# Group sums of one channel half on TensorE, and ScalarE's first statistics pass moved ahead of a filter rounding

## The chip, the cores and the metric

The kernel runs on the 8 cores of one Trainium2 chip. Each core takes one image of the batch of 8 and the whole filter, so the cores do equal work and do not talk to each other. The metric is the device time in microseconds (us) of the slowest core, as a median over runs.

## The reference, cut to what matters

For each image (256 channels, 80 x 80), the input is normalised in 32 groups of 8 channels, convolved with a 3 x 3 filter that carries a low-rank addition, and added to the input:

```
def _gn(v, G=32, eps=1e-5):
    g = v.reshape(B_, G, C_ // G, H_, W_)
    m = jnp.mean(g, axis=(2, 3, 4), keepdims=True)
    s = jnp.var(g, axis=(2, 3, 4), keepdims=True)
    return ((g - m) / jnp.sqrt(s + eps)).reshape(v.shape)
...
base_out = _conv(x, W0)                      # 3x3, 256 -> 256, padding 1
low = _conv(x, lora_A.reshape(8, 256, 3, 3))
delta = jnp.einsum('or,brhw->bohw', lora_B, low)
return x + base_out + 2.0 * delta            # of the normalised x
```

## The kernel before, in words

The 256 channels lie as two halves c = 0, 1 of 128 channels, one channel to a partition. A group of 8 channels is therefore 8 neighbouring partitions. Each half of an image (40 rows) is held in `xs`; the image is loaded in quarters of 20 rows, the last one in two parts. SyncE issues all loads at the start in one order: the low-rank factors, the filter (`w_full`, two parts for each half of the input channels), then the image of half 0 quarter by quarter, then of half 1.

The order of work on each engine is written out by hand, with semaphores between engines. An engine that waits holds up everything behind it in its own list.

1. TensorE makes the low-rank part of the filter (line 910), VectorE adds it to the filter (`merge`, line 542). ScalarE takes sums of squares of the filter, TensorE adds them over partitions with a product by a matrix of ones (line 904, both operands f32, 128x128 by 128x6), and VectorE works out a power of two `w_scale` from them (lines 638 to 654). ScalarE then rounds parts of the filter to f16 (`round_w`, line 424, `w_hi`) and VectorE takes what rounding left (`lo_w`, line 660, `w_lo`).
2. For the statistics of half c, ScalarE takes two of the four quarters, two passes each (`take_stats`: a mean by line 385, squares about it by line 390), and VectorE takes the other two in pieces (`take_pieces`, line 571).
3. `take_moments(c)` on VectorE joins these records to a mean and a variance for each channel (line 594) and sums them over groups of 8 channels. A group sum (`group_sums`) is four small VectorE instructions in a row: a transposition of 32x32 blocks (577), a reduction (579), a copy that spreads the sums (582) and a transposition back (585). It is done twice: once for mean and variance, then for the squared deviation of each channel's mean from the group's. Its results are `neg_mean` (596) and `var` (605).
4. ScalarE takes the root of `var` (`take_root`, line 408), VectorE centres the first rows (632) and works out `row_scale` (614 to 625), then transforms rows of the image (688, 704). ScalarE rounds the transformed rows (`round_first_hi`, line 448) and VectorE takes the rest (724).
5. TensorE runs the products of the convolution (line 929): six units `s`, the first of which (s = 0) begins on channel half 0 alone while half 1 still goes through steps 2 to 4. Ahead of it stand `WARM_PRODUCTS` products on a tile of zeros (line 918), whose result is not used.
6. Products are copied out by ScalarE, added into `xs` by VectorE and stored.

The order around the change, on ScalarE and on VectorE:

```
            act.wait_ge(w_scale_ready, 1)
            for n in range(2):
                round_w(n)
            take_stats(0, 0)
            take_stats(0, 1)
            round_w(2)
            take_stats(1, 0, lambda: take_root(0))
...
            merge(9)
            lo_w(1)
            take_pieces(0, range(PIECES, len(DVE_PIECES[0])))
            take_moments(0)
```

Of the kernel before, what the change touches and what calls it, by code (L numbers as in the profile page):

```python
# [16 lines left out]
ALU = mybir.AluOpType  # L17
ACT = mybir.ActivationFunctionType
AX_X = mybir.AxisListType.X
F32 = mybir.dt.float32  # L20
# [5 lines left out]
P = 128  # L26
CH, H, W = 256, 80, 80
NC = CH // P
# [4 lines left out]
LORA_B = TAPS * TAPS * CH  # L33
NORM_BANK, NORM_COL = 4, CH

WARM_BANK, WARM_PRODUCTS, WARM_COLS = 3, 14, 256
EARLY_BANK, EARLY_PRODUCTS = 7, 16
W_PARTS = ((0, 6), (6, 9))
TILE_ROWS = 4
# [10 lines left out]
RANK = 8  # L50
LORA_SCALE = 2.0
GROUP = 8
EPS = 1e-5


# [32 lines left out]
ACT_COLS = ((QUARTER, QUARTER), (QUARTER, QUARTER))  # L88
DVE_PIECES = [[(q, piece) for q in range(QUARTERS) for piece in range(PIECES)
               if q not in ACT_QUARTERS or piece * PIECE >= ACT_COLS[c][ACT_QUARTERS.index(q)]] for c in range(NC)]  # L90
CONSTS = 5 + NC * len(ACT_QUARTERS)
RECORDS = [len(ACT_QUARTERS) + 2 * len(DVE_PIECES[c]) for c in range(NC)]


# [17 lines left out]
def build(nc, x, w0t, lora_t, out):  # L112
# [3 lines left out]
    with ExitStack() as ctx:  # L116
        def sb(name, shape, dt):
            return ctx.enter_context(nc.sbuf_tensor(name, shape, dt))

        def sem(name):  # L120
            return ctx.enter_context(nc.semaphore(name))
# [37 lines left out]
        grouped = sb("grouped", [P, 4], F32)  # L159
        spread = sb("spread", [P, 32], F32)  # L160
        turn_out = sb("turn_out", [P, 32], F32)
        dev_in = sb("dev_in", [P, 32], F32)
        dev_out = sb("dev_out", [P, 32], F32)
        ps = ctx.enter_context(nc.psum_tensor("ps", [P, 8, 512], F32))
# [34 lines left out]
        pieces_ready = sem("pieces_ready")  # L199
        stat_step = sem("stat_step")  # L200
        mean_ready = sem("mean_ready")
        var_ready = sem("var_ready")
        std_ready = sem("std_ready")
        scale_ready = sem("scale_ready")
# [136 lines left out]
        @block.gpsimd  # L341
        def _(pool):
            nc.gpsimd.memset(lora_bb, 0.0).then_inc(zeros_ready, 1)
            nc.gpsimd.memset(eps_tiny[:], TINY).then_inc(consts_ready, 1)
            nc.gpsimd.memset(ones[:], 1.0).then_inc(consts_ready, 1)
            nc.gpsimd.memset(turn_in[:], 0.0).then_inc(consts_ready, 1)
            nc.gpsimd.memset(dev_in[:], 0.0).then_inc(consts_ready, 1)
            nc.gpsimd.memset(squares[:, 2 * NC:], 0.0).then_inc(consts_ready, 1)
            for c in range(NC):
                for n, cols in enumerate(ACT_COLS[c]):  # L350
                    nc.gpsimd.memset(stats[:, c, n, 0:1], float(cols)).then_inc(consts_ready, 1)

            for n, share in enumerate(MEAN_SHARES):
                nc.gpsimd.memset(share_table[:, n:n + 1], -share).then_inc(tables_ready, 1)
            for j in range(NJ):
                nc.gpsimd.memset(evac_table[:, j:j + 1], ROOT_SHIFT / (W_SCALE * X_SCALE * POINT_NORM[j])
                                 ).then_inc(tables_ready, 1)
            for k, j in enumerate(UNITS[LAST][1]):
                for row in range(TILE_ROWS):
                    at, weight = NJ + k * TILE_ROWS + row, (PB, -PB)[k] ** row  # L360
                    nc.gpsimd.memset(evac_table[:, at:at + 1], weight * ROOT_SHIFT / (W_SCALE * X_SCALE * POINT_NORM[j])
                                     ).then_inc(tables_ready, 1)

            nc.gpsimd.memset(xs[:, 0, :, 0, :], 0.0).then_inc(pads_zero, 1)
            nc.gpsimd.memset(xs[:, 1, :, SLOT_ROWS - 1, :], 0.0).then_inc(pads_zero, 1)

            def copy_halo(c):

                for q in (1, 2):
                    pool.wait_ge(x_loaded[c][q], 16)  # L370
                nc.gpsimd.tensor_copy(xs[:, 0, c, SLOT_ROWS - 1, :], xs[:, 1, c, 1, :]).then_inc(halo_ready, 1)
                nc.gpsimd.tensor_copy(xs[:, 1, c, 0, :], xs[:, 0, c, HALF_ROWS, :]).then_inc(halo_ready, 1)

            copy_halo(0)
            copy_halo(1)

        @block.scalar
        def _(act):
            def take_stats(c, n, between=lambda: None):

                q, cols, record = ACT_QUARTERS[n], ACT_COLS[c][n], stats[:, c, n, :]
                at = len(ACT_QUARTERS) * c + n
                act.wait_ge(x_loaded[c][q], 16)
                rows = quarter(c, q)[:, 0:cols]
                nc.scalar.activation(x_junk[2 * at][:, 0:cols], rows, ACT.Identity, scale=1.0 / cols,
                                     accum_out=record[:, 1:2]).then_inc(rec_mean, 1)
                between()

                act.wait_ge(rec_mean, at + 1)
                nc.scalar.activation(x_junk[2 * at + 1][:, 0:cols], rows, ACT.Square, scale=-1.0,  # L390
                                     bias=record[:, 1:2], accum_out=record[:, 2:3]).then_inc(rec_ready, 1)
# [25 lines left out]
            def round_w(n):  # L417
                if n < FOLDED:

                    act.wait_ge(merged, MERGES * (n // 2 + 1))  # L420
                else:

                    act.wait_ge(g_ready, (n - FOLDED) // NC + 1)
                nc.scalar.activation(w_part(w_hi, n), g_tile(n), ACT.Identity, scale=w_scale[:]).then_inc(whi_ready, 1)  # L424
# [46 lines left out]
                for part in range(2):  # L471
                    w_square_sum(c, part)

            act.wait_ge(w_scale_ready, 1)
            for n in range(2):
                round_w(n)
            take_stats(0, 0)
            take_stats(0, 1)
            round_w(2)
            take_stats(1, 0, lambda: take_root(0))  # L480
# [45 lines left out]
        def _(dve):  # L526
# [6 lines left out]
            def settle():  # L533

                dve.wait_ge(stat_step, steps[0])
# [38 lines left out]
            def group_sums(rows, sums):  # L574

                settle()
                small_step(nc.vector.transpose(turned[:], rows))  # L577
                settle()
                small_step(nc.vector.tensor_reduce(grouped[:], turned[:].rearrange("p (g n) -> p g n", n=GROUP),
                                                   AX_X, ALU.add))  # L580
                settle()
                small_step(nc.vector.tensor_copy(spread[:].rearrange("p (g n) -> p g n", n=GROUP),
                                                 grouped[:, :, None].to_broadcast([P, 4, GROUP])))
                settle()
                small_step(nc.vector.transpose(sums, spread[:]))
                settle()

            def take_moments(c):


                dve.wait_ge(rec_ready, len(ACT_QUARTERS) * (c + 1))
                dve.wait_ge(pieces_ready, sum(len(pieces) for pieces in DVE_PIECES[:c + 1]))
                at = slice(c, c + 1)
                small_step(nc.vector.bn_aggr(turn_in[:, 0:2], stats[:, c, 0:RECORDS[c]].rearrange("p n k -> p (n k)")))
                group_sums(turn_in[:], turn_out[:])
                nc.vector.tensor_scalar(neg_mean[:, at], turn_out[:, 0:1], -1.0 / GROUP, None, ALU.mult  # L596
                                        ).then_inc(mean_ready, 1)
                small_step(nc.vector.tensor_scalar(var_part[:, at], turn_out[:, 1:2], 0.0, GROUP * EPS,
                                                   ALU.max, ALU.add))
                dve.wait_ge(mean_ready, c + 1)  # L600
                small_step(nc.vector.tensor_tensor(deviation[:, at], turn_in[:, 0:1], neg_mean[:, at], ALU.add))
                settle()
                small_step(nc.vector.tensor_tensor(dev_in[:, 0:1], deviation[:, at], deviation[:, at], ALU.mult))
                group_sums(dev_in[:], dev_out[:])
                nc.vector.tensor_scalar(var[:, at], dev_out[:, 0:1], var_part[:, at], 1.0 / GROUP, ALU.add, ALU.mult
                                        ).then_inc(var_ready, 1)
# [50 lines left out]
            def lo_w(n):  # L657

                dve.wait_ge(whi_ready, n + 1)
                nc.vector.scalar_tensor_tensor(out=w_part(w_lo, n), in0=g_tile(n), scalar=w_scale[:],  # L660
                                               in1=w_part(w_hi, n), op0=ALU.mult, op1=ALU.subtract
                                               ).then_inc(wlo_ready, 1)
# [124 lines left out]

            nc.vector.memset(warm[:], 0.0).then_inc(warm_ready, 1)
            dve.wait_ge(consts_ready, CONSTS)
            for n in range(MERGES + 1):  # L790
                merge(n)
            take_w_scale()
# [4 lines left out]
            merge(8)  # L797
            take_pieces(0, range(2, PIECES))
            merge(9)
            lo_w(1)  # L800
            take_pieces(0, range(PIECES, len(DVE_PIECES[0])))
            take_moments(0)
            take_scale(0, lambda: centre(0, 0, 0), lambda: start_transform(0, 0, 0, 0),
                       lambda: end_transform(0, 0, 0, 0))
            start_transform(0, 0, 0, 1)
# [83 lines left out]
        def _(pe):  # L889
# [22 lines left out]

            pe.wait_ge(merged, WARM_BANK + 1)
            pe.wait_ge(mean_ready, 1)
            for _ in range(WARM_PRODUCTS):
                nc.tensor.matmul(ps[:, WARM_BANK, 0:WARM_COLS], warm[:, 0:P], warm[:, P:], start=True, stop=True)  # L918

# [109 lines left out]
```

## Time and profile before

| | |
|---|---|
| median of 3 runs | 190.4 us (190.2 to 190.43) |
| the profiled execution's own time | 190.52 us |
| its span, slowest core (core 5) | 188.7 us; all cores 187.5 to 188.7 us |
| busy share of the span | PE 89%, VectorE 88%, ScalarE 44%, GpSimd 2% |
| chain that ended last, by engine | PE 71%, VectorE 15%, DMA 6%, ScalarE 2% |

The time of an execution is the span of its slowest core and some 1.8 us around it. A busy share is an average over the whole span; the stages at the start have other limits than the long run of products. In the rows, a number after "L" is a line of the kernel, "<-" names what an engine had waited for, and PE stands for TensorE, DVE for VectorE, ACT for ScalarE.

### The profile page before, as it was taken

To read this page: it belongs to the slowest core of one execution; us is meant where nothing else is said; L and a number is where in the kernel's file an instruction comes from. 1 tells how busy PE (TensorE), PEld (TensorE's weight loads), DVE (VectorE), ACT (ScalarE), POOL (GpSimd) and SP (SyncE) were. 2 spreads that over 40 slices of the span, in tenths; PEclk is the share of its full clock that TensorE was granted. 3 is DMA by queue.
4 is the path that set the end of the run, shared out by engine and by line. 5 is a ranking of instruction groups with operands and counts; after the bars stand their busy time and mean duration, and the time that the engine had idled before them with its cause. 6 is when DMAs were issued, how large, how long until landed. Compare 5 with 4: busy or idle time off the path is not lost.

```text
span 188.7 us, 2346 instructions; the slowest of 8 cores (187.5 to 188.7 us)
## 1 busy us (share of the span) xinstructions
PE 167.5 (89%) x934; PEld 95.3 (51%) x934; DVE 166.9 (88%) x206; ACT 82.8 (44%) x90; POOL 3.4 (2%) x38
## 2 busy tenths in 40 slices
PE   7764906799699999999999999999999999999980
PEld 4322304454355555555555555555555555555570
DVE  0053899899999999999999999999999999999982
ACT  3725995878696835553565262005450111000000
POOL 4000001000000000000000000000000000000000
PEclk9955555999999999999999999999999999999997
DMA  3999999000000000000000000000000000564727
GB/s 75 268 285 340 306 338 302 13 0 0 2 0 0 3 0 0 0 3 0 0 0 0 3 0 2 0 3 0 0 0 0 3 0 0 217 293 188 298 107 289
DMA packets 2938, 15.76 MB, mean 84 GB/s; under 512 B 344, under 2 KB 352, under 8 KB 2528
## 3 DMA queue, kind: packets, MB, share of 16 engines
q1 hardware_dynamic: 2928, 15.62, 24.0%
q8 instruction: 7, 0.11, 0.2%
q14 instruction: 3, 0.02, 0.0%
HBM read 9.07 MB, written 6.55 MB: 83 GB/s over the span
## 4 chain that ended last, share of the span: by engine, by line
PE 71%; DVE 15%; DMA 6%; issue 3%; ACT 2%; SPq 1%; POOL 0%; DVEq 0%; POOLq 0%
PE ps L929 70%; DMA w_full<-w0t_dram 6%; DVE stats L571 4%; DVE xs L885 2%; DVE common L688 1%; DVE t_rows L704 1%; DVE w_full L542 1%; PE ps L910 1%; DVE w_lo L660 1%; ACT w_lo L402 1%; DVE xs L632 1%; ACT u L448 1%; DVE u L724 1%; DVE turned L577 0%; SPq L298 0%
## 5 line engine op out<-in xcount | busy, mean ns | idle before, releaser
L929 PE MATMUL ps<-u,w_hi 128*128 128x395 f16 (+3 forms) x588 | 103.2, 330 | 3.7 <-ACT u L448 3.3
L929 PEld LDWEIGHTS ps<-u,w_hi 128*128 128x128 f16 x588 | 56.8, 98 | 45.5 <-issue 2.3
L929 PE MATMUL ps<-u,w_lo 128*128 128x395 f16 (+3 forms) x294 | 53.9, 330 | 0.0
L929 PEld LDWEIGHTS ps<-u,w_lo 128*128 128x128 f16 x294 | 28.6, 98 | 20.2
L460 ACT ACTIVATE prod<-ps,bias,evac_scale 128x800 f32<-128x800 f32 x16 | 15.5, 1012 | 28.1 <-PE ps L929 15.1
L438 ACT ACTIVATE u<-t_rows,row_scale 128x1600 f16<-128x1600 f32 (+1 forms) x12 | 18.2, 1516 | 13.1 <-DVE t_rows L714 9.6
L724 DVE SCALAR_TENSOR_TENSOR u<-t_rows,row_scale,u 128x1600 f16<-128x1600 f32 (+1 forms) x14 | 22.7, 1642 | 1.2 <-ACT u L448 0.7
L688 DVE SCALAR_TENSOR_TENSOR common<-xs 128x1600 f32<-128x1600 f32 (+2 forms) x16 | 22.4, 1402 | 0.0
L542 DVE SCALAR_TENSOR_TENSOR w_full<-ps,w_full 128x512 f32<-128x512 f32 (+1 forms) x10 | 6.0, 632 | 12.8 <-PE ps L910 9.7
L910 PE MATMUL ps<-common 16*128 16x512 f32 (+1 forms) x20 | 13.0, 817 | 1.0 <-DMA common<-lora_dram 1.0
L754 DVE SCALAR_TENSOR_TENSOR xs<-prod,xs 128x800 f32<-128x800 f32 x12 | 11.2, 984 | 0.0
L458 ACT ACTIVATE prod<-ps,evac_scale 128x800 f32<-128x800 f32 x4 | 3.7, 927 | 16.3 <-PE ps L929 16.3
L786 DVE TENSOR_TENSOR xs<-prod,xs 128x1600 f32<-128x1600 f32 x6 | 10.8, 1820 | 0.1
L415 ACT ACTIVATE xs<-xs,neg_mean 128x1600 f32<-128x1600 f32 (+2 forms) x7 | 10.7, 1540 | 0.1
L885 DVE SCALAR_TENSOR_TENSOR xs<-ps,evac_scale,xs 128x400 f32<-128x400 f32 (+2 forms) x20 | 9.3, 542 | 0.6 <-PE ps L929 0.6
L424 ACT ACTIVATE w_hi<-w_full,w_scale 128x768 f16<-128x768 f32 x8 | 7.1, 926 | 3.8 <-DVE w_scale L654 2.0
L910 PEld LDWEIGHTS ps<-common 16*128 16x128 f32 (+1 forms) x20 | 5.2, 268 | 7.0 <-issue 5.4
L918 PE MATMUL ps<-warm 128*128 128x256 f16 x14 | 3.1, 418 | 5.8 <-DVE neg_mean L596 5.8
L711 DVE SCALAR_TENSOR_TENSOR t_rows<-common 128x800 f32<-128x800 f32 x8 | 7.9, 992 | 0.3
L571 DVE BATCH_NORM_STATS2 stats<-xs 128x6 f32<-128x400 f32 x16 | 8.1, 562 | 0.0
L704 DVE SCALAR_TENSOR_TENSOR t_rows<-xs,common 128x400 f32<-128x400 f32 (+2 forms) x8 | 7.9, 986 | 0.1
L875 DVE SCALAR_TENSOR_TENSOR xs<-ps,evac_scale,xs 128x800 f32<-128x800 f32 x8 | 7.8, 1044 | 0.1
(78 smaller groups left out, 102.9 us busy)
## 6 DMA issues: line engine op xcount, KB each, us to landing
xs<-x_dram SPq DMA_DIRECT2D x6, 800.0 KB, 17.4
out_dram<-xs SPq DMA_DIRECT2D x3, 1600.0 KB, 5.7
xs<-x_dram SPq DMA_DIRECT2D x4, 400.0 KB, 20.0
w_full<-w0t_dram SPq DMA_DIRECT2D x2, 768.0 KB, 8.0
out_dram<-xs SPq DMA_DIRECT2D x1, 800.0 KB, 3.7
w_full<-w0t_dram SPq DMA_DIRECT2D x2, 384.0 KB, 9.0
out_dram<-xs SPq DMA_DIRECT2D x1, 480.0 KB, 3.4
out_dram<-xs SPq DMA_DIRECT2D x1, 320.0 KB, 3.0
```

The lines of the kernel that those rows point to most:

```text
L415: nc.scalar.activation(rows, rows, ACT.Identity, bias=neg_mean[:, c:c + 1]).then_inc(act_centred, 1)
L438: nc.scalar.activation(flat(u[:, s % 2, c, 0, tiles_of(g)]), flat(t_rows[:, c, tiles_of(g)]), ACT.Identity, scale=row_scale[:, c:c + 1]).t ...
L460: nc.scalar.activation(dst, src, ACT.Identity, scale=evac_scale[:, j:j + 1], bias=bias[:, SHARE_OF[j], co:co + 1]).then_inc(prod_ready, 1)
L571: nc.vector.bn_stats(stats[:, c, at:at + 2, :].rearrange("p n k -> p (n k)"), quarter(c, q)[:, piece * PIECE:(piece + 1) * PIECE]).then_in ...
L688: nc.vector.scalar_tensor_tensor(out=both_points(common[:, c, tiles], k), in0=two_rows(half, c, near, tiles, k), scalar=scalar, in1=two_ro ...
L704: nc.vector.scalar_tensor_tensor(out=both_points(t_rows[:, c, tiles], k), in0=two_rows(half, c, 0, tiles, k), scalar=A2 * B2, in1=both_poi ...
L724: nc.vector.scalar_tensor_tensor(out=flat(u[:, s % 2, c, 1, tiles_of(g)]), in0=flat(t_rows[:, c, tiles_of(g)]), scalar=row_scale[:, c:c + ...
L754: nc.vector.scalar_tensor_tensor(out=y, in0=plane(part[:, co, :]), scalar=scalar, in1=y, op0=ALU.mult, op1=ALU.add).then_inc(y_done, 1)
L786: nc.vector.tensor_tensor(y, part.rearrange("p c (t w) -> p c t w", w=W), y, ALU.add).then_inc(y_done, 1)
L885: nc.vector.scalar_tensor_tensor(out=y, in0=src, scalar=evac_scale[:, at + row:at + row + 1], in1=y, op0=ALU.mult, op1=ALU.add).then_inc(y ...
L910: nc.tensor.matmul(ps[:, n % 8, 0:cols], lora[0:rows, at:at + P], lora_bb[0:rows, 0:cols], start=True, stop=True).then_inc(delta_ready, 1)
L929: return nc.tensor.matmul(plane(ps[:, bank_of(k, co) + bank, 0:(t1 - t0) * W])[:, :, o0:o1], w[:, ci, UNITS[s][1][k], kw, co * P:(co + 1) ...
```

## The change

Three things are changed. The group sums of half 0 are made by TensorE, as a product with a 128x128 matrix `group_ones` that has ones where two channels are of the same group; VectorE puts `lo_w(1)` between asking for the first sum and reading it. On ScalarE the first pass of the first quarter stands ahead of the wait for `w_scale` and of `round_w(0)`, which comes between its two passes; `round_w(1)` comes after both. The products on zeros go from 14 to 12, they no longer wait for the mean, and stand behind the two sums in TensorE's list. The matrix is built at the start by five more GpSimd fills and six VectorE instructions. Half 1 keeps `take_moments`.

```
-WARM_BANK, WARM_PRODUCTS, WARM_COLS = 3, 14, 256
+WARM_BANK, WARM_PRODUCTS, WARM_COLS = 3, 12, 256
...
+            nc.gpsimd.memset(group_ones[:], 0.0).then_inc(consts_ready, 1)
+            for g in range(GROUPS_IN_BLOCK):
+                nc.gpsimd.memset(group_of_column[:, g * GROUP:(g + 1) * GROUP], float(g)).then_inc(consts_ready, 1)
...
-            act.wait_ge(w_scale_ready, 1)
-            for n in range(2):
-                round_w(n)
-            take_stats(0, 0)
+            def first_w_hi():
+                act.wait_ge(w_scale_ready, 1)
+                round_w(0)
+
+            take_stats(0, 0, first_w_hi)
+            round_w(1)
             take_stats(0, 1)
...
+            def make_group_ones():
+                nc.vector.transpose(group_of_row[:], group_of_column[:]).then_inc(mask_step, 1)
+                dve.wait_ge(mask_step, 1)
+                nc.vector.tensor_tensor(same_group[:], group_of_column[:], group_of_row[:], ALU.is_equal
+                                        ).then_inc(mask_step, 1)
+                dve.wait_ge(mask_step, 2)
+                for b in range(P // 32):
+                    at = slice(32 * b, 32 * (b + 1))
+                    nc.vector.tensor_copy(group_ones[at, at], same_group[at, :]).then_inc(groups_ready, 1)
+
+            def take_first_moments(*between):
+                dve.wait_ge(rec_ready, len(ACT_QUARTERS))
+                dve.wait_ge(pieces_ready, len(DVE_PIECES[0]))
+                at, sums = slice(0, 1), ps[:, NORM_BANK, NORM_COL:NORM_COL + 3]
+                nc.vector.bn_aggr(turn_in[:, 0:2], stats[:, 0, 0:RECORDS[0]].rearrange("p n k -> p (n k)")
+                                  ).then_inc(sums_wanted, 1)
+                between[0]()
+                dve.wait_ge(sums_ready, 1)
+                nc.vector.tensor_scalar(neg_mean[:, at], sums[:, 0:1], -1.0 / GROUP, None, ALU.mult
+                                        ).then_inc(mean_ready, 1)
+                small_step(nc.vector.tensor_scalar(var_part[:, at], sums[:, 1:2], 0.0, GROUP * EPS,
+                                                   ALU.max, ALU.add))
+                dve.wait_ge(mean_ready, 1)
+                small_step(nc.vector.tensor_tensor(deviation[:, at], turn_in[:, 0:1], neg_mean[:, at], ALU.add))
+                settle()
+                nc.vector.tensor_tensor(dev_in[:, 0:1], deviation[:, at], deviation[:, at], ALU.mult
+                                        ).then_inc(sums_wanted, 1)
+                between[1]()
+                dve.wait_ge(sums_ready, 2)
+                nc.vector.tensor_scalar(var[:, at], sums[:, 2:3], var_part[:, at], 1.0 / GROUP, ALU.add, ALU.mult
+                                        ).then_inc(var_ready, 1)
...
+            make_group_ones()
             for n in range(MERGES + 1):
                 merge(n)
...
             merge(9)
-            lo_w(1)
             take_pieces(0, range(PIECES, len(DVE_PIECES[0])))
-            take_moments(0)
+            take_first_moments(lambda: lo_w(1), lambda: None)
...
+            pe.wait_ge(groups_ready, P // 32)
+            pe.wait_ge(w_scale_ready, 1)
+            for n, (rows, columns) in enumerate(((turn_in[:, 0:2], slice(0, 2)), (dev_in[:, 0:1], slice(2, 3)))):
+                pe.wait_ge(sums_wanted, n + 1)
+                nc.tensor.matmul(ps[:, NORM_BANK, NORM_COL + columns.start:NORM_COL + columns.stop], group_ones[:], rows,
+                                 start=True, stop=True).then_inc(sums_ready, 1)
+
             pe.wait_ge(merged, WARM_BANK + 1)
-            pe.wait_ge(mean_ready, 1)
             for _ in range(WARM_PRODUCTS):
```

## Rows read from the trace of the kernel before

**Rows 1.** Spans of the cores: span, mean granted TensorE clock.

```profile
core 5: 188.7 us, clock 0.930
core 6: 187.9 us, clock 0.998
```

**Rows 2.** Chain that ended last, core 5: start us, us, what.

```profile
48.70 2.29 PE ps L929 x12
...
51.01 129.31 PE ps L929 x762
```

**Rows 3.** Timeline of VectorE, core 5: start us, us, instruction, idle time before.

```profile
9.92 2.82 DVE L542 SCALAR_TENSOR_TENSOR w_full<-ps,w_full 128x512 f32<-128x512 f32 x5 [8.85 <-PE ps L910]
...
17.27 0.16 DVE L638 TENSOR_REDUCE w_sum<-ps 128x1 f32<-128x4 f32 x1 [0.85 <-PE ps L904]
...
19.94 1.01 DVE L660 SCALAR_TENSOR_TENSOR w_lo<-w_full,w_scale,w_hi 128x768 f16<-128x768 f32 x1
...
24.64 1.01 DVE L660 SCALAR_TENSOR_TENSOR w_lo<-w_full,w_scale,w_hi 128x768 f16<-128x768 f32 x1
25.57 2.00 DVE L571 BATCH_NORM_STATS2 stats<-xs 128x6 f32<-128x400 f32 x4
27.66 0.40 DVE L594 BATCH_NORM_AGGREGATE turn_in<-stats 128x2 f32<-128x54 f32 x1
...
29.03 0.15 DVE L596 TENSOR_SCALAR neg_mean<-turn_out 128x1 f32<-128x1 f32 x1
...
29.41 0.16 DVE L603 TENSOR_TENSOR dev_in<-deviation 128x1 f32<-128x1 f32 x1
...
30.54 0.21 DVE L605 TENSOR_SCALAR var<-dev_out,var_part 128x1 f32<-128x1 f32 x1
```

**Rows 4.** Timeline of ScalarE, core 5.

```profile
16.33 0.19 ACT L402 ACTIVATION_READ_ACCUMULATOR w_lo<-w_full 128x1 f32 x1
18.55 1.76 ACT L424 ACTIVATE w_hi<-w_full,w_scale 128x768 f16<-128x768 f32 x2 [2.03 <-DVE w_scale L654]
20.22 1.52 ACT L385 ACTIVATE u<-xs 128x1600 bf16<-128x1600 f32 x1
...
26.67 0.19 ACT L390 ACTIVATION_READ_ACCUMULATOR u<-xs,stats 128x1 f32 x1
...
30.78 0.20 ACT L408 ACTIVATE std<-var 128x1 f32<-128x1 f32 x1 [1.58 <-DVE var L605]
```

**Rows 5.** Timeline of TensorE, core 5.

```profile
16.66 0.56 PE L904 MATMUL ps<-squares,ones 128*128 128x6 f32 x2 [4.28 <-ACT w_lo L402]
...
29.33 3.15 PE L918 MATMUL ps<-warm 128*128 128x256 f16 x14 [5.84 <-DVE neg_mean L596]
34.29 4.23 PE L929 MATMUL ps<-u,w_hi 128*128 128x400 f16 x24 [1.81 <-ACT u L448]
```

**Rows 6.** First load of the image, core 5: issue, and us to landing.

```profile
L306 SPq DMA_DIRECT2D xs<-x_dram x1: 507/507/507, 4.8 to 4.8; - x1
...
DMA to landing us min/median/max: 11.9/11.9/11.9
```

**Rows 7.** The same, core 6.

```profile
L306 SPq DMA_DIRECT2D xs<-x_dram x1: 704/704/704, 4.5 to 4.5; - x1
...
DMA to landing us min/median/max: 13.2/13.2/13.2
```

**Rows 8.** Timeline of VectorE, core 6: its first lo_w.

```profile
19.13 1.01 DVE L660 SCALAR_TENSOR_TENSOR w_lo<-w_full,w_scale,w_hi 128x768 f16<-128x768 f32 x1
```

**Rows 9.** Timeline of TensorE, core 7.

```profile
33.63 7.06 PE L929 MATMUL ps<-u,w_hi 128*128 128x400 f16 x24 [1.81 <-ACT u L448]
...
48.66 3.55 PE L929 MATMUL ps<-u,w_hi 128*128 128x400 f16 x20
```

**Rows 10.** Windows, core 7: busy us of each engine, PEclk, DMA share, GB/s.

```profile
39.00:39.50 0.50, 0.50 (x3) 0.21 (x2) 0.50 (x2) 0.50 (x2) 0.00 (x0) 0.58 0.00 0
```

**Rows 11.** Windows, core 5.

```profile
32.50:33.00 0.50, 0.00 (x0) 0.00 (x0) 0.50 (x2) 0.10 (x2) 0.50 (x2) 0.78 0.60 234
```

More of the change, by code:

```diff
@@ L52 @@
 GROUP = 8
+GROUPS_IN_BLOCK = 32 // GROUP
 EPS = 1e-5
@@ L90 @@
                if q not in ACT_QUARTERS or piece * PIECE >= ACT_COLS[c][ACT_QUARTERS.index(q)]] for c in range(NC)]
-CONSTS = 5 + NC * len(ACT_QUARTERS)
+CONSTS = 6 + GROUPS_IN_BLOCK + NC * len(ACT_QUARTERS)
 RECORDS = [len(ACT_QUARTERS) + 2 * len(DVE_PIECES[c]) for c in range(NC)]
@@ L161, in build @@
         turn_out = sb("turn_out", [P, 32], F32)
+        group_of_column = sb("group_of_column", [P, 32], F32)
+        group_of_row = sb("group_of_row", [P, 32], F32)
+        same_group = sb("same_group", [P, 32], F32)
+        group_ones = sb("group_ones", [P, P], F32)
         dev_in = sb("dev_in", [P, 32], F32)
@@ L201, in build @@
         mean_ready = sem("mean_ready")
+        mask_step = sem("mask_step")
+        groups_ready = sem("groups_ready")
+        sums_wanted = sem("sums_wanted")
+        sums_ready = sem("sums_ready")
         var_ready = sem("var_ready")
```

## The prediction

> **What bounds the kernel now.** I read the table of cores first, then the chain that ended last, then the start of the program engine by engine, and last the loads and the clock on other cores.
>
> The spans of the cores differ by about 1 us, and core 5 is the slowest [rows 1]. On it the chain is two things [rows 2]: from 51.01 us on, TensorE's products without a gap to the end of that piece, 129.31 us long; before that, whatever lets the products of channel half 1 begin at 48.70. From that start to the end of the span is 188.7 - 48.70 = 140.0 us, which the change does not touch. So the change is worth what it moves that start.
>
> The start is set by VectorE. In its timeline [rows 3] it works almost without a break from the first `lo_w` at 19.94 to `var` at 30.54, and the chain stays mainly on it through the moments of half 1 up to the row scale that lets ScalarE round the rows TensorE waits for. TensorE has nothing to do between the low-rank products and the products on zeros at 29.33, so its own time there costs nothing [rows 5]. ScalarE waits: 2.03 us for `w_scale` before its first rounding at 18.55, and 1.58 us for `var` before the root [rows 4]. An edit that brings `var` forward on VectorE therefore brings the start of half 1 forward by the same amount, as long as ScalarE and the loads keep up.
>
> **The change on the slowest core, step by step.**
>
> *`lo_w(1)` leaves the place ahead of the last pieces.* From its start to that of the next instruction is 25.57 - 24.64 = 0.93 us [rows 3]. The records are joined (line 594) 0.93 us earlier, at 26.73 in place of 27.66. That asks ScalarE to have its records by then; in the trace they end at 26.67 + 0.19 = 26.86 [rows 4]. Here the moved pass counts. It needs the first quarter, which lands at 4.8 + 11.9 = 16.7 us [rows 6], when ScalarE has just finished the filter's squares at 16.33 + 0.19 = 16.52 [rows 4]. The pass with its readout takes 1.52 + 0.19 = 1.71, so it ends at 18.4, just before the 18.55 at which the rounding could start anyway. It fits into the 2.03 us of waiting, and the later passes move forward by up to 1.7 us, to about 25.2; the third quarter's landing may take some of that back. Either way it is ahead of 26.73.
>
> *The first group sum.* Before, from the join to `neg_mean` took 29.03 - 27.66 = 1.37 us [rows 3]. After, the join (0.40) is followed by two things side by side: `lo_w(1)` on VectorE, 0.93 to 1.01, so 1.33 to 1.41 in all; and the way through TensorE. That price has a near row: the f32 product by the matrix of ones, the same 128x128 weights. ScalarE's last readout ends at 16.52, the product runs from 16.66 for 0.56, VectorE reads it at 17.27 [rows 3 to 5]: 0.75 us there and back. So 0.40 + 0.75 = 1.15, and `lo_w(1)` covers it. I take 1.37, no change. Without that cover the stretch would be 0.22 shorter, but `lo_w(1)` would have to stand elsewhere at its full 0.93.
>
> *The second group sum.* Nothing covers it. Before, from `neg_mean` to `var` 30.54 - 29.03 = 1.51. After: up to the squared deviation 29.41 - 29.03 = 0.38, its 0.16, and 0.75 for TensorE: 1.29. It saves 0.22. Bounds: if VectorE's first read of PSUM costs 0.1 more at each of its two places, nearly nothing is saved; below 0.56 for the product there is no row.
>
> The Trainium skill, in "FP8 and Floating Point Precision", section "TensorE Precision Notes", says that true f32 takes four passes through the array. The row of line 904 has two records for its one product, 0.56 us together [rows 5], and the reader of the result starts 0.05 us after them; if four meant twice the row, the sum would lose 0.56 here and 0.34 at the first sum. The row is of the same kind of product, so I go by it.
>
> So `var` comes 0.93 + 0 + 0.22 = 1.15 us earlier on core 5.
>
> *Costed at nothing.* Five more GpSimd fills and VectorE's six small steps for `group_ones` lie in the 8.85 us that VectorE waits at the start for the first low-rank product [rows 3]; without that cover six steps would cost about as much as six of its small instructions, 1 to 1.3 us. The two sums on TensorE stand in a gap of 5.84 us before the products on zeros [rows 5]. ScalarE's root needs `var` 1.15 earlier, and waits 1.58 for it now [rows 4], so it stays ahead. No DMA is issued or moved.
>
> *The products on zeros.* Before, they begin 34.29 - 29.33 = 4.96 us ahead of the first real product [rows 5]. After, they begin at the second sum, 34.29 - 30.54 = some 3.8 us ahead of it: 12 of them, some 2.7 us. The granted clock tells what they do. On core 5 it rises between 32.5 and 33.0, after the 14 products, from 1.2 to 2.4 GHz [rows 11]; on core 7 only between 39.0 and 39.5 [rows 10], well into the real products, and there the first 24 took 7.06 in place of 4.23 us [rows 9, 5]. Still that cost core 7 little. On core 5 half 1 begins 48.70 - 34.29 = 14.41 after the first product [rows 2, 5]; on core 7 that would be 33.63 + 14.41 = 48.04, and it began at 48.66 [rows 9]: 0.6 late, after using up all of TensorE's waiting. So a late rise is mostly hidden, in this kernel as in the changed one, and I cost the step at nothing. If the cover is gone, each further microsecond at 1.2 GHz costs half a microsecond.
>
> **The wait that is added.** ScalarE now waits for the first quarter ahead of `round_w(0)`. Queued behind it are that rounding and, on VectorE, the first `lo_w`, and behind that all of VectorE's list. On core 5 there is room. On core 6 the filter came early and the image late: the quarter lands at 4.5 + 13.2 = 17.7 [rows 7]; pass and readout to 19.4, rounding (half of 1.76) to 20.3 [rows 4], while its first `lo_w` now starts at 19.13 [rows 8]. It is 1.15 us late, all that the change saves. So core 6 stays at 187.9 [rows 1], while core 5 falls to 188.7 - 1.15 = 187.55; the cores between them gain in part. The slowest then ends at about 187.9: a gain of 0.8 us. From the profiled execution's 190.52 that is 189.7; the median of the runs shown is 0.1 lower, so 189.6.
>
> **Rivals.**
>
> *All cores gain in full* (0.15). If the first quarters land as on core 5, the slowest falls by 1.15: 189.25. For it: landing varies with each execution. Against it: eight cores load at once, and one of them is the late one.
>
> *The first quarter comes late: slower* (0.08). Past the point where a core's `lo_w` starts 1.15 later than the slowest core's does now, at 21.1, every microsecond of landing is one of the end. Back from there by 0.88 and 1.71, that is a landing at 18.5, 0.8 us after core 6's. At 19.3 it gives 0.8 us more than now: 191.2. For it: core 6 shows how the wait bites. Against it: the loads move at a steady rate, and the landings read are 16.7 and 17.7.
>
> *The clock takes it back* (0.12). The real products start earlier against the end of the products on zeros, and 12 may raise the clock on fewer cores. If it rises 1.2 us later against the first product than on core 7, half of that, 0.6, is lost on that core: 190.2 if it is the slowest, no difference. Against it: on core 7 the clock already rises 5.6 us after the first product, and its span is not the longest.
>
> *The f32 sums cost twice the row* (0.03): core 5 keeps 1.15 - 0.56 - 0.34 = 0.25, core 6 loses 0.9: 188.8, about 190.5. This is the case in which the change does not do what it says.
>
> **How the numbers follow.** My forecast, 189.6, gets 0.62; its own range, by the landing of the quarters, is 189.3 to 190.0. About 0.2% (0.4 us) is what a measurement of this kernel can tell from no change. Faster takes the forecast and the first rival: 0.77. No difference takes the clock and the f32 case: 0.15. Slower: 0.08. The range for 8 in 10 goes from 189.1, the full gain with the spread of the runs, to 190.3, which takes in the clock.
>
> **What would show it.** Right: in the changed profile, ScalarE's first pass starts before 18 us and its first rounding right at `w_scale` on some cores and late on others; the join comes about 0.9 earlier on a core where it is not late; `neg_mean` follows `lo_w(1)` at once; `dev_in` to `var` takes about 0.9 in place of 1.13; half 1 begins 0.8 to 1.15 earlier. Wrong: a wait of VectorE for TensorE behind `lo_w(1)`; a first `lo_w` more than 1.2 late on the slowest core; TensorE without a gap before half 1 on the slowest core, which would make it the bound there.

## The result, and the profile after

The changed kernel takes 188.69 us in the median; the kernel before took 190.1 to 190.4 in the runs beside it. Some executions of either kernel show two or more cores at a granted clock of about 0.8 and last 25 to 26 us longer (214.8 to 215.8 us); only the others are compared here, now and below. Their ratio is 0.9918, with a 95% interval of 0.9905 to 0.9931. Of 190.4 that is 1.56 us less, from 1.31 to 1.81. Run once more beside other kernels it gave 0.9925 (0.9912 to 0.9937). The prediction had faster, but 0.8 us of it, and a range from 189.1 to 190.3: the time lies below the range.

The spans of the cores, which answer to [rows 1], are lower on every core but no longer led by core 5:

```profile
core 1: 186.9 us, clock 0.925
core 2: 186.8 us, clock 0.932
core 3: 186.9 us, clock 0.925
core 4: 185.3 us, clock 0.919
core 5: 186.7 us, clock 0.933
core 6: 186.5 us, clock 0.924
```

The chain that ended last is now that of core 3, and has the shape of [rows 2]: from the start of half 1 (TensorE's first product on channel half 1) to the end of the span is 186.9 - 46.84 = 140.1 us, as it was 140.0. All that was gained was gained ahead of it.

```profile
46.84 2.29 PE ps L986 x12
...
49.15 129.30 PE ps L986 x762
```

VectorE on core 3, which answers to [rows 3]. Line 620 is the join, the instruction that joins the records of the statistics; `dev_in` is the squared deviation:

```profile
19.54 1.01 DVE L710 SCALAR_TENSOR_TENSOR w_lo<-w_full,w_scale,w_hi 128x768 f16<-128x768 f32 x1
20.64 0.69 DVE L556 SCALAR_TENSOR_TENSOR w_full<-ps,w_full 128x512 f32<-128x512 f32 x1
...
22.35 0.69 DVE L556 SCALAR_TENSOR_TENSOR w_full<-ps,w_full 128x512 f32<-128x512 f32 x1
...
26.34 0.40 DVE L620 BATCH_NORM_AGGREGATE turn_in<-stats 128x2 f32<-128x54 f32 x1
26.65 0.95 DVE L710 SCALAR_TENSOR_TENSOR w_lo<-w_full,w_scale,w_hi 128x768 f16<-128x768 f32 x1
27.52 0.15 DVE L624 TENSOR_SCALAR neg_mean<-ps 128x1 f32<-128x1 f32 x1
...
27.90 0.16 DVE L631 TENSOR_TENSOR dev_in<-deviation 128x1 f32<-128x1 f32 x1
28.73 0.22 DVE L635 TENSOR_SCALAR var<-ps,var_part 128x1 f32<-128x1 f32 x1 [0.68 <-PE ps L970]
```

Counted from the first `lo_w`, three stretches are shorter. To the join: 26.34 - 19.54 = 6.80 in place of 27.66 - 19.94 = 7.72, so 0.92. From the join to `neg_mean`: 1.18 in place of 1.37, so 0.19. From there to `var`: 1.21 in place of 1.51, so 0.30. The sum is 1.41. (The start of half 1 came 1.86 earlier than on core 5 before. Most of the other 0.45 is that the filter's squares ended at 16.13 on core 3 here and at 16.52 on core 5 there, which is how the loads fell; from `var` to the start of half 1 it is 18.11 in place of 18.16.)

TensorE on core 3, which answers to [rows 5]:

```profile
26.88 0.56 PE L970 MATMUL ps<-turn_in,group_ones 128*128 128x2 f32 x2 [3.79 <-DVE turn_in L620]
28.11 0.58 PE L970 MATMUL ps<-dev_in,group_ones 128*128 128x1 f32 x2 [0.67 <-DVE dev_in L631]
28.56 2.72 PE L975 MATMUL ps<-warm 128*128 128x256 f16 x12
32.42 5.95 PE L986 MATMUL ps<-u,w_hi 128*128 128x400 f16 x24 [1.15 <-ACT u L460]
...
46.84 4.52 PE L986 MATMUL ps<-u,w_hi 128*128 128x400 f16 x24 [0.33 <-ACT u L460]
```

The two sums take what the row of line 904 said, 0.56 us. TensorE still waits for ScalarE's rounding when half 1 begins, 0.33 us, so it is not the bound there on this core. On cores 4 and 7 it begins half 1 without a wait, though no later than the others: 18.13 and 18.12 us behind `var`.

ScalarE on core 3, which answers to [rows 4]: the first pass waits for its quarter until 16.62, runs in the time that was spent waiting for `w_scale`, and the rounding starts at 18.16, 0.05 after `w_scale`.

```profile
16.62 1.54 ACT L397 ACTIVATE u<-xs 128x1600 bf16<-128x1600 f32 x1 [0.50 <-DMA xs<-x_dram]
18.07 0.19 ACT L397 ACTIVATION_READ_ACCUMULATOR u<-xs 128x1 f32 x1
18.16 0.93 ACT L436 ACTIVATE w_hi<-w_full,w_scale 128x768 f16<-128x768 f32 x1
...
28.98 0.20 ACT L420 ACTIVATE std<-var 128x1 f32<-128x1 f32 x1
```

On core 1 the first quarter came later against the filter, as on core 6 in the prediction. VectorE there:

```profile
18.95 0.69 DVE L556 SCALAR_TENSOR_TENSOR w_full<-ps,w_full 128x512 f32<-128x512 f32 x1 [0.82 <-PE ps L960]
19.98 1.02 DVE L710 SCALAR_TENSOR_TENSOR w_lo<-w_full,w_scale,w_hi 128x768 f16<-128x768 f32 x1 [0.33 <-ACT w_hi L436]
20.91 0.68 DVE L556 SCALAR_TENSOR_TENSOR w_full<-ps,w_full 128x512 f32<-128x512 f32 x1
...
22.47 0.67 DVE L556 SCALAR_TENSOR_TENSOR w_full<-ps,w_full 128x512 f32<-128x512 f32 x1
...
26.44 0.40 DVE L620 BATCH_NORM_AGGREGATE turn_in<-stats 128x2 f32<-128x54 f32 x1
```

Its first `lo_w` starts 0.44 later than on core 3, and its join only 0.10 later. The steps between the merges tell why: from `lo_w` to the next merge 0.93 in place of 1.10, from that to the next 1.56 in place of 1.71. On core 3, as before the change, a merge follows the low-rank product that it needs from TensorE: each product shows two records, which start 0.855 us apart, and the merges come 1.71 apart (18.93, 20.64, 22.35). VectorE has a little time in hand there, and a late `lo_w` uses it up. From `lo_w` to the join it is 6.46 against 6.80: about 0.33 us of lateness costs nothing. The other cores agree: where the first pass starts 1.14, 1.24, 1.35 and 1.52 us behind the end of the squares (cores 5, 7, 1 and 6), the join comes 10.21, 10.21, 10.30 and 10.48 behind it. So the quarter may come up to some 1.25 behind the squares for nothing, and from there on it is carried one for one.

### The profile page after: what moved, and what is told of

It is laid out like the page before. It is cut to its first block, busy times and chain, and to the rows that moved or that the text cites. A ratio compares the mean times of both kernels' runs of the same rounds, so it can differ in the third digit from the quotient of the medians.

```text
span 186.9 us, 2353 instructions; the slowest of 8 cores (185.3 to 186.9 us)
## 1 busy us (share of the span) xinstructions
PE 169.5 (91%) x936; PEld 96.4 (52%) x936; DVE 166.5 (89%) x204; ACT 83.0 (44%) x90; POOL 3.5 (2%) x43
## 4 chain that ended last, share of the span: by engine, by line
PE 72%; DVE 15%; DMA 5%; issue 2%; ACT 2%; SPq 1%; POOL 0%; DVEq 0%; POOLq 0%
PE ps L986 70%; DMA w_full<-w0t_dram 5%; DVE stats L585 4%; DVE xs L935 2%; DVE common L738 1%; DVE t_rows L754 1%; ACT w_lo L414 1%; DVE w_full L556 1%; PE ps L960 1%; DVE w_lo L710 1%; DVE xs L682 1%; ACT u L460 1%; DVE u L774 1%; SPq L307 0%; PE ps L970 0%
## 5 line engine op out<-in xcount | busy, mean ns | idle before, releaser
L986 PE MATMUL ps<-u,w_hi 128*128 128x395 f16 (+3 forms) x588 | 104.7, 333 | 1.5 <-ACT u L460 1.5
L986 PEld LDWEIGHTS ps<-u,w_hi 128*128 128x128 f16 x588 | 57.5, 99 | 44.2 <-issue 3.4
L761 DVE SCALAR_TENSOR_TENSOR t_rows<-common 128x800 f32<-128x800 f32 x8 | 7.9, 993 | 0.3
L764 DVE SCALAR_TENSOR_TENSOR t_rows<-common 128x800 f32<-128x800 f32 x8 | 7.9, 985 | 0.0
```

What stands on the lines that cost most here:

```text
L986: return nc.tensor.matmul(plane(ps[:, bank_of(k, co) + bank, 0:(t1 - t0) * W])[:, :, o0:o1], w[:, ci, UNITS[s][1][k], kw, co * P:(co + 1) ...
```

## The experiments

The theory: the gain is VectorE work taken out of its list (two group sums of four instructions each), less the waits for TensorE that nothing covers; ScalarE's order and the products on zeros matter only where they would be late. The rivals: the moved pass carries the gain; or the term of 0.93 us is worth that by itself, since it brings `var` forward.

**ScalarE's order of before in the changed kernel.**

```diff
-            take_stats(0, 0, first_w_hi)
-            round_w(1)
+            act.wait_ge(w_scale_ready, 1)
+            for n in range(2):
+                round_w(n)
+            take_stats(0, 0)
```

> The changed kernel with ScalarE's order of before (both first roundings ahead of all statistics passes). Theory: the gain comes from VectorE's list, and ScalarE's order is worth only what its records would come late. Without it they end 10.34 us after the filter's squares, and VectorE can join them at 10.21; so 0.1 to 0.25 us is lost and VectorE's first lo_w is on time on every core: 188.7 to 189.0. Rival: the moved pass is what lets the join come forward at all; then 0.5 to 0.9 is lost, 189.2 to 189.6.

Measured: 188.7 to 188.8 us, ratio 0.9935 (0.9920 to 0.9949). The join, on core 3, waits for ScalarE (timeline of VectorE):

```profile
26.46 0.40 DVE L618 BATCH_NORM_AGGREGATE turn_in<-stats 128x2 f32<-128x54 f32 x1 [0.26 <-ACT u L402]
```

The squares ended at 16.08 there, so the join is 10.38 us behind them, 0.17 later than in the changed kernel (26.34 - 16.13 = 10.21). Most of the gain stays without the moved pass, and the first rival falls; what it adds is near what the measurement can tell.

**ScalarE's new order alone, in the kernel before.** The same edit the other way round, made in the kernel before.

> The kernel before with ScalarE's new order alone. Theory: no gain, since VectorE and not ScalarE sets the join; a late first quarter may cost up to 0.3 us: 190.3 to 190.7, and in the trace the join stays 11.1 us after the filter's squares. Rival (ScalarE's wait was on the path): 189.9 or less.

Measured: ratio 1.0003 (0.9991 to 1.0015). No gain: on core 2 the join is 27.21 - 16.07 = 11.14 us behind the squares, the same as before (27.66 - 16.52 = 11.14 on core 5). On cores 4 to 7 it is 0.2 to 0.5 later, 11.37 to 11.63, and still no time is lost that can be told.

**`lo_w(1)` back ahead of the last pieces, TensorE's sums kept.**

```diff
             merge(9)
+            lo_w(1)
             take_pieces(0, range(PIECES, len(DVE_PIECES[0])))
-            take_first_moments(lambda: lo_w(1), lambda: None)
+            take_first_moments(lambda: None, lambda: None)
```

> The changed kernel with lo_w(1) back ahead of the last pieces, so that VectorE has nothing to do while TensorE makes the first sum. Theory: the gain is VectorE work taken away less the waits that nothing covers; the join comes 0.93 us later, and join to neg_mean shrinks from 1.18 to about 1.1: 0.85 lost, 189.4 to 189.7. Rival (TensorE's sums are the gain by themselves): 0 to 0.3 lost, 188.7 to 189.0.

Measured: ratio 0.9975 (0.9964 to 0.9987), 0.48 us gained in place of 1.56. Both waits are now open (VectorE, core 3):

```profile
27.52 0.40 DVE L620 BATCH_NORM_AGGREGATE turn_in<-stats 128x2 f32<-128x54 f32 x1
28.66 0.16 DVE L624 TENSOR_SCALAR neg_mean<-ps 128x1 f32<-128x1 f32 x1 [0.74 <-PE ps L971]
...
29.88 0.22 DVE L635 TENSOR_SCALAR var<-ps,var_part 128x1 f32<-128x1 f32 x1 [0.68 <-PE ps L971]
```

Join to `var` is 2.36 us, against 2.88 of VectorE's own sums [rows 3] and 2.39 in the changed kernel, which has `lo_w(1)` inside. So TensorE's sums alone are worth 0.5 us, and the cover 0.9: two thirds of the gain come from what stands in the wait.

**`lo_w(1)` moved, VectorE's own sums kept.** This is the kernel before with ScalarE's new order, which by itself gives nothing, and this edit:

```diff
             merge(9)
-            lo_w(1)
...
             round_lo(0, 0, 0)
+            lo_w(1)
             take_pieces(1, range(2))
```

> The kernel before, VectorE's own group sums, with ScalarE's new order and lo_w(1) moved behind the first round_lo. Theory: var comes 0.9 us earlier and half 0 starts earlier on TensorE, but lo_w(1) still stands in VectorE's list ahead of half 1, so the start of half 1 does not move: 190.2 to 190.6. Rival (the term of 0.93 us in the prediction is worth that by itself, as it brings var forward): 189.4 to 189.7.

Measured: ratio 1.0009 (0.9998 to 1.0020), no gain. On core 5 the join is 26.35 - 16.04 = 10.31 us behind the squares, 0.83 sooner than before, and `var` with it; half 1 does not follow. VectorE on that core:

```profile
29.22 0.21 DVE L607 TENSOR_SCALAR var<-dev_out,var_part 128x1 f32<-128x1 f32 x1
34.76 1.01 DVE L662 SCALAR_TENSOR_TENSOR w_lo<-w_full,w_scale,w_hi 128x768 f16<-128x768 f32 x1
```
TensorE there, at the start of half 1:

```profile
48.26 4.01 PE L931 MATMUL ps<-u,w_hi 128*128 128x400 f16 x21 [0.97 <-ACT u L448]
```

From `var` to the start of half 1 is 19.04 us in place of 48.70 - 30.54 = 18.16: the 0.88 us is given back where `lo_w(1)` now stands. The second rival falls. `var` is a milestone, not the measure; the measure is VectorE's list up to half 1.

**The first quarter made late**, by loading the second ahead of it.

```diff
+                parts = ((0, 1, 0, 20), (0, 21, 20, 40), (1, 1, 40, 60), (1, 21, 60, 70), (1, 31, 70, 80))
+                for n in ((1, 0, 2, 3, 4) if c == 0 else (0, 1, 2, 3, 4)):
+                    half, slot_row, r0, r1 = parts[n]
```

> The changed kernel with the second quarter of half 0 loaded ahead of the first, which then lands some 2.4 us later. By the prediction's own rule (each microsecond past a landing of 18.5 is one of the end, one for one from the first lo_w): the first lo_w 2.5 us late, 1.15 gained, so 191.6 to 192.0. Theory now: VectorE's merges behind the first lo_w are paced by TensorE's low-rank products, which takes up 0.33 us, and the change itself gives 1.4: 190.9 to 191.4. In the trace the join then comes 12.2 to 12.6 us after the filter's squares, in place of 10.2.

Measured: 190.98 us, ratio 1.0045 (1.0028 to 1.0062), 2.3 us more than the changed kernel beside it. ScalarE on core 2:

```profile
19.45 1.54 ACT L398 ACTIVATE u<-xs 128x1600 bf16<-128x1600 f32 x1 [3.41 <-DMA xs<-x_dram]
```
And VectorE:

```profile
21.94 1.02 DVE L711 SCALAR_TENSOR_TENSOR w_lo<-w_full,w_scale,w_hi 128x768 f16<-128x768 f32 x1 [2.39 <-ACT w_hi L437]
...
28.41 0.40 DVE L621 BATCH_NORM_AGGREGATE turn_in<-stats 128x2 f32<-128x54 f32 x1
```

The squares ended at 16.05. The join is 12.36 behind them, 2.15 later than 10.21, and `lo_w` to join is 28.41 - 21.94 = 6.47, as on core 1 above: the 0.33 us in hand is used up, and the rest is carried one for one (3.40 - 1.25 = 2.15). It is so on every core: the pass starts 3.16 to 4.31 behind the squares, and the join 8.95 to 8.96 behind the pass. This is the slower rival of the prediction, brought about by the order of the loads; its price, 191.6 to 192.0 here, was put too high, by what VectorE has in hand and by the gain that was put too low.

**The changed kernel once more.**

> The changed kernel once more, beside the others on the same chip. Theory: 188.6 to 189.0, a ratio to the kernel before of 0.990 to 0.994, and in the trace the join 10.2 us after the filter's squares on cores whose first quarter lands less than 1.25 us after the squares, later by the rest on the others; join to var 2.39. Rival (part of the first result was how the loads fell): ratio 0.994 to 0.996.

Measured: 188.70 us, ratio 0.9925 (0.9912 to 0.9937). The first result came again, and the rival's 0.994 to 0.996 lies outside the interval.

**No products on zeros** (12 to 0 in the changed kernel).

> The changed kernel without any of the 12 products on zeros. Theory: VectorE sets the start of half 1, and TensorE's waiting ahead of it hides a late rise of the clock on most cores: 188.6 to 189.0. Rival (TensorE is the bound ahead of half 1 on the slowest core): the clock rises only within the first products on every core, and the time is 0.4 to 0.8 longer, 189.1 to 189.5.

Measured: 188.93 us, ratio 0.9935 (0.9920 to 0.9950); the repeat beside it 0.9925. The intervals overlap: the products on zeros are worth 0.2 us or nothing in the changed kernel. Without them the first 24 products took 5.74 to 7.15 us on all 8 cores, but only on cores 2 and 6 does half 1 begin more than 18.11 us behind `var` (18.29 and 18.81): the rest of the late clock is hidden.

**Centring put into the second wait.** The list after the first sum becomes:

```diff
-            take_first_moments(lambda: lo_w(1), lambda: None)
-            take_scale(0, lambda: centre(0, 0, 0), lambda: start_transform(0, 0, 0, 0),
-                       lambda: end_transform(0, 0, 0, 0))
-            start_transform(0, 0, 0, 1)
+            take_first_moments(lambda: lo_w(1), lambda: centre(0, 0, 0))
+            take_scale(0, lambda: start_transform(0, 0, 0, 0), lambda: end_transform(0, 0, 0, 0),
+                       lambda: start_transform(0, 0, 0, 1))
             end_transform(0, 0, 0, 1)
```

> The changed kernel with VectorE's centring of the first rows moved from behind var into the second wait for TensorE, and each of the three steps that follow in the scale's gaps moved up by one. Theory (VectorE's list plus the waits that nothing covers): the wait of 0.68 us at var is filled by 1.0 us of work that has to be done anyhow, so 0.5 to 0.7 us is gained over the change: 187.9 to 188.3, and in the trace VectorE doesn't wait for TensorE at var. Rival (var sets the time, as the prediction puts it, and var comes 0.2 later here): 188.7 to 189.0, no gain.

Measured: ratio 0.9926 (0.9902 to 0.9950), no better than the change beside it. The expectation missed, though VectorE did what it should: from the squared deviation to the first `round_lo` is 32.65 - 28.10 = 4.55 us on core 3, in place of 33.31 - 27.90 = 5.41 in the changed kernel. The reason is on TensorE (core 3):

```profile
28.76 2.72 PE L974 MATMUL ps<-warm 128*128 128x256 f16 x12
32.35 6.82 PE L985 MATMUL ps<-u,w_hi 128*128 128x400 f16 x24 [0.86 <-ACT u L460]
...
45.10 2.20 PE L985 MATMUL ps<-u,w_lo 128*128 128x400 f16 x12
47.13 4.23 PE L985 MATMUL ps<-u,w_hi 128*128 128x400 f16 x24
```

The first 24 products took 6.82 us, where 4.23 is the time at 2.4 GHz [rows 5], and half 1 begins without any wait: on this core, as on 6 others of the 8, TensorE has become the bound ahead of half 1. On the slowest core, 6, the root was late as well, behind a late quarter of half 1. From `var` to the start of half 1 it is 17.00 us on core 7, which waits, and up to 18.15 on the others. This is the clock rival of the prediction, reached one step later.

**The same with 16 products on zeros, and the change with 17.**

```diff
-WARM_BANK, WARM_PRODUCTS, WARM_COLS = 3, 12, 256
+WARM_BANK, WARM_PRODUCTS, WARM_COLS = 3, 16, 256
```

> The kernel with centring in the wait, and 16 products on zeros in place of 12, so that TensorE is busy from the second sum up to about the first real product (16 x 0.213 us at 1.2 GHz against a gap of 0.86 us now). Theory: the centring gave VectorE 0.86 us, but 7 of 8 cores then began half 1 without a wait on TensorE, since its clock rose only 4 to 5 us into half 0; with the gap closed it rises sooner, more cores wait for VectorE again, and the gain shows: 188.0 to 188.4. Rival (the gap is not what matters, TensorE stays the bound): 188.5 to 188.9.

Measured: ratio 0.9893 (0.9876 to 0.9910), runs of 187.69 to 188.27 us: the lowest ratio of all versions. TensorE on core 3:

```profile
28.82 3.58 PE L974 MATMUL ps<-warm 128*128 128x256 f16 x16
32.40 4.59 PE L985 MATMUL ps<-u,w_hi 128*128 128x400 f16 x24
...
46.23 4.52 PE L985 MATMUL ps<-u,w_hi 128*128 128x400 f16 x24 [1.11 <-ACT u L460]
```

The products on zeros now run up to the first real one, the first 24 take 4.59 us, and half 1 waits for ScalarE again, on all 8 cores. From the first product to half 1 is 13.83 us in place of 14.78, and from `var` to half 1 16.99 to 17.06 on every core. Against the changed kernel the way from the join to half 1 is 0.87 shorter (2.64 + 17.00 in place of 2.40 + 18.11). The time gained less than that; in this profile VectorE on the slowest core, 4, waited 1.09 us for a late image quarter ahead of the join. On core 2 the granted clock rises to 2.4 GHz at about 32.0, 1.2 us behind the first real product at 30.79. Windows of that core, with PEclk as the third number from the end:

```profile
31.50:32.00 0.50, 0.50 (x3) 0.21 (x2) 0.50 (x1) 0.50 (x1) 0.00 (x0) 0.50 0.42 170
32.00:32.50 0.50, 0.50 (x4) 0.29 (x3) 0.50 (x2) 0.50 (x2) 0.00 (x0) 0.99 0.08 32
```

> The changed kernel with 17 products on zeros in place of 12, which closes the gap of 1.15 us there. Theory: VectorE sets the start of half 1 in it, so an earlier clock gives nothing: 188.5 to 188.9, as with 12. Rival (TensorE's clock is a bound of the change too): 188.0 to 188.4.

Measured: two runs to compare, 188.54 and 188.60 us, too few for an interval; they lie within the 188.53 to 188.83 with 12. The times alone don't settle it, but the trace bears the theory out: the first 24 products take 4.23 to 5.17 us on all 8 cores, half 1 waits 1.12 us or more for ScalarE on each, and it still begins 18.10 to 18.16 behind `var`, as in the first profile with 12 (18.10 to 18.17). In the repeat with 12 two cores, not the slowest, took 18.36 and 18.46, so there the clock was a bound on them by some 0.3.

> The kernel with centring in the wait once more, beside the two others. Theory: as the first time no more than 0.2 us better than the change: 188.4 to 188.8, and most cores begin half 1 without a wait of TensorE. Rival (its first time fell on late loads, one core's filter squares 0.4 us later than on any other): 188.0 to 188.3.

Measured: 188.40 us, ratio 0.9908 (0.9894 to 0.9921). Between theory and rival: in this profile 5 of 8 cores began half 1 without a wait. So centring alone gains 0 to 0.3 us over the change, by where the clock rises in each execution; with the gap closed it is 0.5 to 0.6 us by the middle of the ratios (0.9893 against 0.9918 and 0.9925), though its interval overlaps that of the first of these a little. What the closed gap adds to centring in time (0.9893 against 0.9908 and 0.9926) is not shown, as the intervals overlap; in the traces it is.

## Why the prediction was wrong, step by step

*What bounds the kernel*: right. The stretch behind the start of half 1 is 140.1 against 140.0 us, and VectorE's list sets the start.

*`lo_w(1)` leaves the stretch ahead of the join, 0.93*: right as a size (0.92). As a reason it was half the story: by itself the move gives nothing (ratio 1.0009). It counts because `lo_w(1)` stands in a wait. The prediction's rule that whatever brings `var` forward brings half 1 forward holds only if the work does not come back between `var` and half 1.

*First group sum, no change; second, 0.22*: mis-sized. They gave 0.19 and 0.30. `lo_w(1)` starts 0.31 behind the join's start and hands over after 0.87, where 0.40 and 0.93 to 1.01 were added up; and the second sum needs 0.83 from the squared deviation to `var` where 0.16 + 0.75 were. The way through TensorE is 0.67 to 0.68, the 0.75 having a longer handover from ScalarE in it. Together the core that isn't held up gains 1.41, not 1.15.

*The late first quarter takes it all on core 6, so the slowest core gains 0.8*: this is the step that failed, together with the size of the two sums. The wait is real: in the changed profile 7 cores wait for that quarter longer than core 3, and the first `lo_w` of core 1 is 0.44 late. But the prediction carried such a delay one for one from the first `lo_w` to the end, 1.15 on core 6. In the runs 0.33 us of it vanish where VectorE's merges wait for TensorE's low-rank products anyway, and the pass hands over to the rounding after 1.54 (16.62 to 18.16 on core 3) where 1.71 were added up. By the measured terms, a core gains 1.41 less what its quarter lands later than 1.25 us behind its squares. For core 6 before (17.67 against 15.71) that is 1.41 - 0.71 = 0.70, to 187.2; for core 5 187.3, and no other core's quarter came later than 1.27 behind its squares; so the slowest falls by 1.4 and the median to 189.0, below the range and inside both measured intervals. Either correction alone would have left the sum inside the range, at about 189.3: with 1.41 gained and 1.15 lost core 6 ends at 187.6, and with 1.15 gained and 0.71 lost core 5 at 187.55.

*Costed at nothing*: right for the fills and the matrix (VectorE's six steps end at 3.6 us on core 3, its first merge starts at 9.66), and for the root. ScalarE's records can also be late: on core 2 of the changed profile the join waits 0.41 for them behind a late third quarter, which the text had only as "may take some of that back".

*The f32 price*: the new sums show two records and 0.56 to 0.58 us at a granted clock of 0.50, as the row of line 904 did. The four passes that the Trainium skill states for true f32 ("FP8 and Floating Point Precision", section "TensorE Precision Notes") do not make twice that here. The low-rank products agree with the four: one of 512 columns, f32, shows two records as well and comes every 1.71 us at a granted clock of 0.50, while a product on zeros of 256 columns, f16, takes (3.57 - 2.72) / 4 = 0.21 at that clock (16 of them against 12, on core 2), so some 0.43 for 512. So two records can hold four passes, and the row had nothing left to double.

*The clock*: rightly left out of the sum. The rival had its place: it decided the next step, the centring. With 12 products on zeros and the gap of 1.15 us the first 24 real ones took 5.83 to 6.47 us on six cores of the changed profile and 4.23 on two; with 16 or 17 and the gap closed they took 4.23 to 5.17 on all. The Trainium skill, in "TensorE: Matmul & The Clock Gate", section "Why this matters for your kernels", advises keeping TensorE busy continuously to get to its full clock. These figures agree, but for the two cores that got there with the gap. In the change itself, where VectorE is the bound, the two runs with the gap closed show no gain.

*The rivals*: the full gain on all cores, given 0.15, is the case that came nearest, but not for its reason. Its condition was that the first quarters land as on core 5 before, 0.2 behind the squares; in the changed profile they were waited for until 1.0 to 1.5 behind them on 7 of 8 cores, and the time that VectorE has in hand took that up. Its size was itself 0.26 short (1.15 against 1.41).

## What to carry to other kernels

Count an engine's list up to the point that sets the end, not the time of a milestone on the way: moving work past a milestone gained nothing here, putting it into a wait gained 0.9 us. A delay is carried one for one only through instructions that wait for nothing else; look for waits in hand, even of a tenth of a microsecond, between the delay and the end. When the bounding engine has been relieved by about a microsecond, look at once at the one behind it.

## What was not expected of the hardware

A small product between two VectorE steps, 128x128 f32 weights and 1 column, costs 0.83 us from the start of the step that feeds it to the start of the step that reads it, at a granted clock of 0.50; with four dependent VectorE steps over 32x32 blocks in its place it is 1.13 [rows 3]. With 2 columns, behind the join, it is 1.14 (28.66 - 27.52, nothing in the wait) against 1.37. The gain per sum is small; the time that VectorE has free meanwhile, 0.68 us, is larger.

The 12 products on zeros, 2.7 us of TensorE, have no effect on the changed kernel's time that can be told (0.9935 without, 0.9925 with). With the gap of 1.15 us between them and the real ones they raise the clock in time on some cores only. On cores 2 and 5 of the changed profile it was up before the first real product (core 2: first product 32.50, clock 0.88 in the half microsecond from 31.5); on the others it rose 3 to 5 us behind it (core 3: first product 32.42, clock 0.55 in the half microsecond from 35.5). Without a gap it rose 1.2 us behind the first real product on core 2 of the kernel with 16.
